# A recommender tower on one core: the last two tiles of one embedding table by a one-hot product on TensorE in place of two gathers

## The chip, the core and the metric

One core of a Trainium2 chip runs the kernel. The metric is the device time in microseconds of one execution, from the program's start to its end. TensorE is called PE, VectorE DVE, ScalarE ACT, GpSimd POOL and SyncE SP in the rows.

## The reference

For 512 samples, 26 embedding rows of 128 numbers are looked up (nine tables of 1000 rows, eight of 1250, table 20 among them, eight of 12500, one of 125000). With the dense features they make 27 vectors per sample; all 351 dot products of two different vectors, with the dense features in front and behind, go through a perceptron.

```python
e = jnp.stack([tbl_0[ids[:, 0]], ..., tbl_25[ids[:, 25]]], axis=1)
combined = jnp.concatenate([dense_features[:, None, :], e], axis=1)      # 512 x 27 x 128
interactions = jnp.einsum('bfd,bgd->bfg', combined, combined)
z = jnp.concatenate([dense_features, interactions[:, iu, ju]], axis=1)   # iu, ju: upper triangle
h = jnp.concatenate([z, dense_features], axis=1)
h = jnp.maximum(h @ W_top1 + b_top1, 0.0)    # 607 -> 512
h = jnp.maximum(h @ W_top2 + b_top2, 0.0)    # 512 -> 256
y = h @ W_top3                               # 256 -> 1
```

## The kernel before

The 512 samples are four tiles of 128 (`TILES`). The kernel builds `xt`, the 27 vectors of every sample with the 128 dimensions on the partitions, and then multiplies each sample's 27 columns with themselves.

The columns come in three ways. **One-hot products**: the nine tables of 1000 rows (`ONEHOT_FEATURES`) are loaded whole, eight rows to each of 125 partitions. ScalarE rounds a table to `table_hi` (float32r) and writes the rounded values a second time into PSUM (`high`, which lies in the banks `mps`); VectorE subtracts these from the table to get `table_lo`. VectorE compares the ids with the row numbers (`onehot`, a ring of 8), and PE multiplies `table_hi` and `table_lo` with each one-hot step (L665, L666). The tables are taken in five units, the first of one table, the others of two. The last unit is computed for tiles 0 and 1 first, and for tiles 2 and 3 in the eight stages `("rest", k)`. **Sixteen tables by gathers**: GpSimd issues 64 indirect DMAs (L351), each of 8 samples x 16 tables, into a ring of 32 buffers `rows`; PE transposes four such chunks as one `("group", g)` (L694) into one of two PSUM banks, and ScalarE copies them to `xt` (L391). Groups 4 t to 4 t + 3 belong to tile t. **The single table 20**: four gathers of 128 samples each (L344), ahead of the 64 on GpSimd; four transposes (L689), one copy (L399).

The rest of the program is in one list, `STAGES`, which PE follows in order, and ScalarE and VectorE with it, each taking what is its own: `("part", t, g)` are 32 of a tile's 128 small products of 27 columns (L731, the columns of one sample; a float32 product is two weight loads and two matmuls, so the trace shows 64); `("z", t)` is the transposing of the products on VectorE (L568) and the picking of the pairs; `("pairs", t)` their transposes on PE (L748); `hidden1`, `hidden2` and `output` the perceptron (L770 and L774, L796, L806), through the two banks of `mps`. The last tile's stages are cut finer at the end. SP issues the loads; a table waits until the buffer of the table four before it has been split (`lo_ready`), and the weights stand behind the tables.

```python
for t in range(TILES):
    nc.gpsimd.indirect_dma_start(single_rows[:, t, :], None, single_table, ...)
pool.wait_ge(row_of_ready, 1)
for c in range(N_CHUNKS):
    if c >= ROWS_RING:
        pool.wait_ge(xps_filled, chunk_item(c - ROWS_RING) + 1)
    nc.gpsimd.indirect_dma_start(rows[:, c % ROWS_RING, :], None, sixteen_tables, ...)
```

Of the kernel before, what the change touches and what calls it, by code (L numbers as in the profile page):

```python
# [5 lines left out]
BATCH, DIM = 512, 128  # L6
# [13 lines left out]
SINGLE = 20  # L20
SIXTEEN = [3, 4, 5, 7, 12, 13, 14, 1, 2, 9, 10, 11, 16, 17, 19, 0]
# [16 lines left out]
def slot_of(n):  # L38
# [33 lines left out]

STAGES = [("rest", 0), ("rest", 1), ("part", 0, 0), ("rest", 2), ("part", 0, 1), ("group", 4), ("rest", 3),
          ("rest", 4), ("part", 0, 2), ("rest", 5), ("group", 5), ("rest", 6), ("part", 0, 3), ("z", 0), ("rest", 7),
          ("group", 6), ("group", 7),
          ("part", 1, 0), ("part", 1, 1), ("pairs", 0), ("hidden1", 0, 0), ("part", 1, 2), ("hidden1", 0, 1),
          ("part", 1, 3), ("z", 1), ("hidden1", 0, 2), ("hidden1", 0, 3), ("group", 8), ("hidden2", 0, 0), ("hidden2", 0, 1),
# [16 lines left out]
for what, g, *last in STAGES:  # L94
    if what == "group":
        XPS_ITEMS.append(("group", g * CHUNKS_PER_GROUP, CHUNKS_PER_GROUP))
    elif what == "rest" and g == ROWS_PER_PART - 1:
        XPS_ITEMS.append(("rest",))
    elif what == "last group" and not last[0]:
        XPS_ITEMS += [("group", g * CHUNKS_PER_GROUP, CHUNKS_PER_GROUP - 1),  # L100
                      ("group", (g + 1) * CHUNKS_PER_GROUP - 1, 1)]
# [25 lines left out]
def build(nc, dense, gather_ids, onehot_ids, tables, single_table, sixteen_tables, w_dense, w_pairs, b1, w2, b2, w3, out):  # L127
# [6 lines left out]
    with ExitStack() as ctx:  # L134
# [6 lines left out]
        gidx = sb("gidx", [P, TILES + N_CHUNKS], i32)  # L141
# [6 lines left out]
        single_rows = sb("single_rows", [P, TILES, DIM])  # L148
# [45 lines left out]

        high = mps[0:ROW_PARTS].rearrange("p h c -> p (h c)")
# [9 lines left out]
        single_gathered = sem("single_gathered")  # L205
        gathered = {i: sem(f"gathered{i}") for i, item in enumerate(XPS_ITEMS) if item[0] == "group"}
# [44 lines left out]
        REST_ITEM = XPS_ITEMS.index(("rest",))  # L251
# [48 lines left out]
        def _(sp):  # L300
# [21 lines left out]
            sp.dma_start(w2_sb[:], w2).then_inc(weights_loaded, 16)  # L322

# [5 lines left out]
        def _(pool):  # L329
# [3 lines left out]
                           channel_multiplier=ROWS_PER_PART).then_inc(iota_made, 1)  # L333
            nc.gpsimd.memset(ident[:], 0.0).then_inc(masks_cleared, 1)
# [8 lines left out]
            for t in range(TILES):  # L343
# [12 lines left out]
        def _(act):  # L356
# [27 lines left out]
            def copy_xps(i):  # L384
# [13 lines left out]
                elif item[0] == "single":  # L398
                    nc.scalar.copy(xt[:, :, :, SINGLE_SLOT], home[:, 0].rearrange("d (t b) -> d t b", b=P)).then_inc(xps_copied, 1)  # L399
# [26 lines left out]
            before += 1  # L426

# [446 lines left out]
```

## Time and profile before

| | |
|---|---|
| median of 3 runs | 106.66 us (106.34 to 107.16) |
| the profiled execution | 105.67 us |
| its span, first to last instruction | 103.9 us |
| mean granted clock of PE | 0.967 |
| PE busy | 92.1 us, 89% |
| GpSimd busy | 69.0 us, 66% |
| VectorE busy | 52.3 us, 50% |
| ScalarE busy | 47.9 us, 46% |

A share of busy time is an average over the span. Matmuls overlap, so a PE that is busy is not at its peak. GpSimd's time between two gathers is not counted as busy. The profiled execution's time is the span and 1.77 us around it.

### The profile page before, as it was taken

What the parts mean: (1) busy time and instruction counts of PE and PEld (TensorE: products, weight loads), DVE (VectorE), ACT (ScalarE), POOL (GpSimd) and SP (SyncE); (2) the same over time, 40 slices, a digit from 0 to 9 for tenths busy, and PEclk for the clock granted to TensorE, in tenths of its full rate; (3) what the DMA queues carried; (4) which work ended last, traced back from release to release, by engine and by line L of the source; (5) the groups of instructions that cost most, each with busy time, mean ns of one, the idle gap of its engine ahead of it and who ended that gap; (6) DMA issues with size and microseconds to landing.
All of it is one profiled execution on the core that took longest, in us unless ns stands there. A gap on an engine that the chain in (4) does not pass through costs nothing.

```text
span 103.9 us, 3361 instructions
## 1 busy us (share of the span) xinstructions
PE 92.1 (89%) x1489; PEld 76.1 (73%) x1489; DVE 52.3 (50%) x98; ACT 47.9 (46%) x78; POOL 69.0 (66%) x78
## 2 busy tenths in 40 slices
PE   0499949999999999999997599999999998968992
PEld 0117817788888888999885498998898997824970
DVE  5568969989879998930043203611107220107311
ACT  4289699675984974520146010541235122224030
POOL 5777777778778777777777777777777777700000
PEclk9999995899999999999999957999999999999999
DMA  1799999989999962122222122222222212210000
GB/s 34 205 247 249 216 226 225 232 211 241 230 250 234 215 205 76 46 50 60 58 54 57 50 57 55 52 50 55 52 63 60 63 54 57 51 32 0 0 6 1
DMA packets 4799, 11.38 MB, mean 109 GB/s; under 512 B 1935, under 2 KB 1935, under 8 KB 4784
## 3 DMA queue, kind: packets, MB, share of 16 engines
q1 hardware_dynamic: 2590, 6.68, 26.0%
q0 software_dynamic: 2176, 4.46, 17.8%
q8 instruction: 12, 0.20, 0.9%
q10 hardware_dynamic: 18, 0.02, 0.1%
q14 instruction: 3, 0.02, 0.1%
HBM read 11.15 MB, written 0.00 MB: 107 GB/s over the span
## 4 chain that ended last, share of the span: by engine, by line
PE 66%; DMA 12%; POOL 6%; issue 5%; ACT 4%; DVE 3%; SPq 2%; DVEq 0%
PE xps L665 10%; PE xps L666 9%; DMA table<-tbl 8%; POOL rows L351 6%; PE gps L731 6%; PE mps L774 6%; PE xps L694 6%; PE mps L796 6%; PE gps L665 5%; PE gps L666 5%; PE xps L731 4%; PE gps L786 3%; DMA rows<-sixteen_tables,row_of 2%; PE mps L770 2%; DMA gidx<-gather_ids 2%
## 5 line engine op out<-in xcount | busy, mean ns | idle before, releaser
L351 POOL DMA_INDIRECT rows<-sixteen_tables,row_of x64 | 63.3, 989 | 19.5 <-issue 18.3
L550 DVE TENSOR_SCALAR onehot<-ids_sb,row_id 125x1024 fp32r<-125x1024 int16 (+1 forms) x40 | 25.4, 696 | 1.5 <-ACT ids_sb L362 1.5
L665 PE MATMUL xps<-onehot,table_hi 125*128 125x512 f32 (+1 forms) x48 | 18.2, 389 | 1.4 <-ACT ids_sb L362 1.4
L666 PE MATMUL xps<-onehot,table_lo 125*128 125x512 f32 (+1 forms) x48 | 17.4, 372 | 0.0
L391 ACT COPY xt<-xps 128x512 f32<-128x512 f32 (+2 forms) x17 | 9.3, 570 | 15.2 <-PE xps L694 15.2
L598 DVE TENSOR_SCALAR h<-mps,b_sb 128x128 f32<-128x128 f32 x10 | 3.5, 349 | 20.5 <-PE mps L774 12.9
L665 PEld LDWEIGHTS xps<-onehot,table_hi 125*128 125x128 f32 x48 | 9.7, 202 | 3.5 <-ACT ids_sb L362 1.9
L535 DVE TENSOR_TENSOR table_lo<-table,mps 125x1024 fp32r<-125x1024 f32 (+1 forms) x9 | 10.4, 1159 | 2.9 <-ACT mps L382 2.9
L774 PE MATMUL mps<-pairs_t,wp 117*128 117x128 f32 x72 | 10.9, 290 | 0.4 <-DVE pairs_t L587 0.4
L666 PEld LDWEIGHTS xps<-onehot,table_lo 125*128 125x128 f32 x48 | 9.6, 201 | 1.4
L694 PE MATMUL xps<-ident,rows 128*128 128x128 f32 x64 | 9.5, 277 | 1.0 <-DMA rows<-sixteen_tables,row_of 1.0
L665 PE MATMUL gps<-onehot,table_hi 125*128 125x512 f32 (+1 forms) x32 | 10.3, 342 | 0.0
L774 PEld LDWEIGHTS mps<-pairs_t,wp 117*128 117x128 f32 x72 | 9.6, 203 | 0.7 <-DVE pairs_t L587 0.6
L666 PE MATMUL gps<-onehot,table_lo 125*128 125x512 f32 (+1 forms) x32 | 10.1, 336 | 0.0
L382 ACT CAST mps<-table 125x1024 fp32r<-125x1024 f32 (+1 forms) x9 | 8.8, 977 | 2.4 <-DVE table_lo L535 2.4
L379 ACT CAST table_hi<-table 125x1024 fp32r<-125x1024 f32 (+1 forms) x9 | 9.3, 1030 | 0.8 <-DMA table<-tbl 0.8
L452 ACT ACTIVATE h<-mps,b_sb 128x128 f32<-128x128 f32 x10 | 3.7, 367 | 12.1 <-PE mps L774 10.2
L694 PEld LDWEIGHTS xps<-ident,rows 128*128 128x128 f32 x64 | 7.2, 141 | 2.5 <-issue 1.4
L731 PE MATMUL xps<-xt 128*27 128x27 f32 x512 | 6.8, 199 | 1.8 <-issue 1.1
L796 PE MATMUL mps<-h,w_sb 128*128 128x128 f32 x64 | 8.3, 279 | 0.1
L568 DVE STREAM_TRANSPOSE z<-gps 128x288 f32<-128x288 f32 x6 | 2.4, 455 | 11.4 <-PE gps L731 11.4
L731 PEld LDWEIGHTS xps<-xt 128*27 128x27 f32 x512 | 5.7, 111 | 3.3 <-issue 1.5
(71 smaller groups left out, 112.9 us busy)
## 6 DMA issues: line engine op xcount, KB each, us to landing
table<-tbl SPq DMA_DIRECT2D x8, 480.0 KB
rows<-sixteen_tables,row_of POOLq DMA_INDIRECT x64, 4.9
wp<-w_pairs SPq DMA_DIRECT2D x1, 702.0 KB
wd<-w_dense SPq DMA_DIRECT2D x1, 512.0 KB, 9.5
w_sb<-w SPq DMA_DIRECT2D x1, 512.0 KB
table<-tbl SPq DMA_DIRECT2D x2, 240.0 KB
dense_t<-dense SPq DMA_DIRECT2D x1, 256.0 KB, 9.8
table<-tbl SPq DMA_DIRECT2D x8, 20.0 KB
```

The source lines that it names most:

```text
L351: nc.gpsimd.indirect_dma_start(rows[:, c % ROWS_RING, :], None, sixteen_tables, bass.IndirectOffsetOnAxis(ap=row_of[:, c:c + 1], axis=0),) ...
L379: nc.scalar.copy(table_hi[:, n % SPLIT_RING, first:], table[:, n % TABLE_RING, first:]).then_inc(hi_ready, 1)
L382: nc.scalar.copy(high[:, first * DIM:].bitcast(f32r), table[:, n % TABLE_RING, first:]).then_inc(high_ready, 1)
L391: nc.scalar.copy(xt[:, t].rearrange("d (s q) m -> d q s m", q=Q)[:, q:q + nq, :, SIXTEEN_SLOT:SIXTEEN_SLOT + 16], home[:, 0, 0:item[2] * P ...
L535: nc.vector.tensor_tensor(table_lo[:, n % SPLIT_RING, first:], table[:, n % TABLE_RING, first:], high[:, first * DIM:].rearrange("p (k d) ...
L550: nc.vector.tensor_scalar(onehot[:, step % ONEHOT_RING, 0:width], ids_of(u), row_id[:, k:k + 1], None, ALU.is_equal).then_inc(onehot_dve, 1)
L665: nc.tensor.matmul(o, table_hi[:, r, k, :], ids, start=(k == 0 and (x == 0 or u < LAST_UNIT)), stop=False)
L666: last = nc.tensor.matmul(o, table_lo[:, r, k, :], ids, start=False, stop=(k == ROWS_PER_PART - 1 and (x > 0 or u < LAST_UNIT)))
L694: last = nc.tensor.transpose(home[:, 0, x * P:(x + 1) * P], rows[:, (item[1] + x) % ROWS_RING, :], ident[:])
L731: last = nc.tensor.matmul(products(t)[s * Q:s * Q + N_SLOTS, q // Q_PER_BANK, c:c + N_SLOTS], x, x, start=True, stop=True)
L774: last = nc.tensor.matmul(o, wp[:, c, cols], pairs_t[:, c, :], start=False, stop=(c == K_CHUNKS - 1))
L796: last = nc.tensor.matmul(o, w2_sb[:, k, n * P:(n + 1) * P], h1[:, k, 0:P], start=(k == 0), stop=(k == N1 - 1))
```

## The change

The ids of table 20 for the last two tiles (`LATE_TILES`) are no longer gathered. GpSimd issues two gathers of single rows in place of four, PE transposes two, ScalarE copies 256 columns of them. For the last two tiles the whole table of 1250 rows is loaded, ten rows to a partition (`LATE_PER_PART`), into two buffers of the table ring once table 6 is split; its 256 ids, as int16, are spread over the partitions by a DMA. ScalarE makes the high parts in three casts behind its copy of the last unit's columns, VectorE the low parts in two subtractions. VectorE makes ten one-hot steps of 256 columns, six behind the pairs of tile 0 and four behind `("hidden1", 0, 1)`, and PE ten times two products, `("late", 0)` to `("late", 4)` ahead of `("hidden2", 0, 0)` and the other five ahead of `("hidden2", 0, 1)`; ScalarE copies 256 columns. In the list of stages `("rest", 7)` stands ahead of `("z", 0)`, group 7 between the two first parts of tile 1, and group 8 behind `hidden2` of tile 0.

```diff
@@ the list of stages (PE, ScalarE and VectorE)
-          ("rest", 4), ("part", 0, 2), ("rest", 5), ("group", 5), ("rest", 6), ("part", 0, 3), ("z", 0), ("rest", 7),
-          ("group", 6), ("group", 7),
+          ("rest", 4), ("part", 0, 2), ("rest", 5), ("group", 5), ("rest", 6), ("part", 0, 3), ("rest", 7), ("z", 0),
+          ("group", 6), ("part", 1, 0), ("group", 7), ("late ids", 0, 6), ("part", 1, 1), ("pairs", 0), ("hidden1", 0, 0), ("part", 1, 2), ("hidden1", 0, 1), ("late ids", 6, 10),
...
+          ("late", 0), ("late", 1), ("late", 2), ("late", 3), ("late", 4), ("hidden2", 0, 0),
+          ("late", 5), ("late", 6), ("late", 7), ("late", 8), ("late", 9), ("hidden2", 0, 1), ("group", 8),
@@ SP, behind the weights
+            sp.dma_start(late_ids[:], late_single_ids.unsqueeze(0).to_broadcast([P, LATE_TILES * P])).then_inc(late_ids_loaded, 16)
+            sp.wait_ge(lo_ready, 7)
+            rows_of = single_table.rearrange("(p k) d -> p k d", k=LATE_PER_PART)
+            sp.dma_start(late_table[0:ROW_PARTS_MAIN], rows_of[0:ROW_PARTS_MAIN]).then_inc(late_loaded, 16)
+            sp.dma_start(late_table[ROW_PARTS_MAIN:], rows_of[ROW_PARTS_MAIN:]).then_inc(late_loaded, 16)
@@ GpSimd
+            nc.gpsimd.iota(late_row_id_i[:], pattern=[[1, LATE_PER_PART]], base=0,
+                           channel_multiplier=LATE_PER_PART).then_inc(iota_made, 1)
...
-            for t in range(TILES):
+            for t in range(SINGLE_TILES):
                 nc.gpsimd.indirect_dma_start(
@@ ScalarE
+            act.wait_ge(late_loaded, 32)
+            act.wait_ge(xps_filled, UNITS_ITEM[unit_of(6)] + 1)
+            nc.scalar.copy(late_hi[:], late_table[:]).then_inc(late_high, 1)
+            act.wait_ge(lo_ready, N_ONEHOT)
+            nc.scalar.copy(high.bitcast(f32r), late_table[:, 0:ROWS_PER_PART].rearrange("p k d -> p (k d)")).then_inc(late_high, 1)
+            act.wait_ge(late_low, 1)
+            nc.scalar.copy(high[:, 0:(LATE_PER_PART - ROWS_PER_PART) * DIM].bitcast(f32r),
+                           late_table[:, ROWS_PER_PART:].rearrange("p k d -> p (k d)")).then_inc(late_high, 1)
@@ VectorE
+            for i, k in enumerate((slice(0, ROWS_PER_PART), slice(ROWS_PER_PART, LATE_PER_PART))):
+                dve.wait_ge(late_high, i + 2)
+                nc.vector.tensor_tensor(late_lo[:, k], late_table[:, k], high[:, 0:(k.stop - k.start) * DIM].rearrange(
+                    "p (k d) -> p k d", d=DIM), ALU.subtract).then_inc(late_low, 1)
+            def late_comparisons(first, end):
...
+                for k in range(first, end):
+                    nc.vector.tensor_scalar(late_hot[:, k], late_ids[0:ROW_PARTS], late_row_id[:, k:k + 1], None,
+                                            ALU.is_equal).then_inc(late_onehot, 1)
@@ PE
+            def late(k):
+                if k == 0:
+                    if xps_before[LATE_ITEM] is not None:
+                        pe.wait_ge(xps_copied, xps_before[LATE_ITEM] + 1)
+                    pe.wait_ge(late_high, 1)
+                    pe.wait_ge(late_low, 2)
+                pe.wait_ge(late_onehot, k + 1)
+                home = home_of(LATE_ITEM)[:, 0, 0:LATE_TILES * P]
+                nc.tensor.matmul(home, late_hi[:, k], late_hot[:, k], start=(k == 0), stop=False)
+                last = nc.tensor.matmul(home, late_lo[:, k], late_hot[:, k], start=False, stop=(k == LATE_PER_PART - 1))
```

PE, from group 6 to the first hidden layer of tile 0, before. Line L694 is a group's transposes, L731 a part, L748 the pairs' transposes.

```order
199 L694 MATMUL xps<-ident,rows 128x128 [waits gathered13,xps_copied]
200 L694 MATMUL xps<-ident,rows 128x128 x3
201 L694 MATMUL xps<-ident,rows 128x128 [waits gathered14,xps_copied]
202 L694 MATMUL xps<-ident,rows 128x128 x3
203 L731 MATMUL xps<-xt 27x27 [waits xps_copied]
204 L731 MATMUL xps<-xt 27x27 x31
205 L731 MATMUL xps<-xt 27x27 [waits xps_copied]
206 L731 MATMUL xps<-xt 27x27 x31
207 L748 MATMUL mps<-ident,pairs 117x128 [waits pairs_top]
208 L748 MATMUL mps<-ident,pairs 117x128 [waits pairs_ready,pairs_top] x2
```

The same place in the changed kernel, where these are the lines L768, L805 and L822.

```order
199 L768 MATMUL xps<-ident,rows 128x128 [waits gathered13,xps_copied]
200 L768 MATMUL xps<-ident,rows 128x128 x3
201 L805 MATMUL xps<-xt 27x27 [waits xps_copied]
202 L805 MATMUL xps<-xt 27x27 x31
203 L768 MATMUL xps<-ident,rows 128x128 [waits gathered14,xps_copied]
204 L768 MATMUL xps<-ident,rows 128x128 x3
205 L805 MATMUL xps<-xt 27x27 [waits xps_copied]
206 L805 MATMUL xps<-xt 27x27 x31
207 L822 MATMUL mps<-ident,pairs 117x128 [waits pairs_top]
208 L822 MATMUL mps<-ident,pairs 117x128 [waits pairs_ready,pairs_top] x2
```

Group 7 has moved from ahead of the first part of tile 1 to between its first two parts.

PE, around the second hidden layer of tile 0 (L796), before:

```order
220 L770 MATMUL mps<-dense_t,wd_sum 128x128 [waits mps_dve]
221 L774 MATMUL mps<-pairs_t,wp 128x128 x3
222 L694 MATMUL xps<-ident,rows 128x128 [waits gathered15,xps_copied]
223 L694 MATMUL xps<-ident,rows 128x128 x3
224 L796 MATMUL mps<-h,w_sb 128x128 [waits mps_act]
225 L796 MATMUL mps<-h,w_sb 128x128 [waits mps_dve]
226 L796 MATMUL mps<-h,w_sb 128x128 [waits mps_act]
227 L796 MATMUL mps<-h,w_sb 128x128 [waits mps_dve] x2
228 L796 MATMUL mps<-h,w_sb 128x128 x3
229 L748 MATMUL mps<-ident,pairs 117x128 [waits pairs_top,mps_act]
230 L748 MATMUL mps<-ident,pairs 117x128 [waits pairs_ready,pairs_top] x2
```

In the changed kernel, where that layer is L870 and the late product L746 and L747:

```order
220 L844 MATMUL mps<-dense_t,wd_sum 128x128 [waits mps_dve]
221 L848 MATMUL mps<-pairs_t,wp 128x128 x3
222 L746 MATMUL xps<-onehot,table_hi 128x256 [waits late_low,late_onehot,late_high,xps_copied]
223 L747 MATMUL xps<-onehot,table_lo 128x256
...
231 L747 MATMUL xps<-onehot,table_lo 128x256
232 L870 MATMUL mps<-h,w_sb 128x128 [waits mps_act]
...
235 L870 MATMUL mps<-h,w_sb 128x128 [waits mps_dve]
236 L746 MATMUL xps<-onehot,table_hi 128x256 [waits late_onehot]
...
245 L747 MATMUL xps<-onehot,table_lo 128x256
246 L870 MATMUL mps<-h,w_sb 128x128 [waits mps_dve]
247 L870 MATMUL mps<-h,w_sb 128x128 x3
248 L768 MATMUL xps<-ident,rows 128x128 [waits gathered16,xps_copied]
```

The late product stands ahead of each half of the layer, and the group that stood ahead of the layer stands behind it.

ScalarE, from the last copies of the one-hot units on, before. L396 copies a unit's columns, L391 a group's, L467 makes pairs.

```order
37 L391 COPY xt<-xps 128x8x4x16 [waits xps_filled] x2
38 L396 COPY xt<-gps 128x256x2 [waits xps_filled]
39 L391 COPY xt<-xps 128x8x4x16 [waits xps_filled,biases_loaded]
40 L391 COPY xt<-xps 128x8x4x16 [waits xps_filled]
41 L467 COPY pairs<-z 128x117 [waits z_ready]
42 L467 COPY pairs<-z 128x65 [waits z_ready]
43 L396 COPY xt<-xps 128x256x2 [waits xps_filled]
```

In the changed kernel these are L423, L418 and L507; L461 to L465 are the late casts.

```order
37 L418 COPY xt<-xps 128x8x4x16 [waits xps_filled] x2
38 L423 COPY xt<-gps 128x256x2 [waits xps_filled]
39 L461 CAST table_hi<-table 125x1280 [waits xps_filled,late_loaded]
40 L463 CAST mps<-table 125x1024 [waits lo_ready]
41 L465 CAST mps<-table 125x256 [waits late_low]
42 L418 COPY xt<-xps 128x8x4x16 [waits xps_filled,biases_loaded]
43 L418 COPY xt<-xps 128x8x4x16 [waits xps_filled]
44 L423 COPY xt<-xps 128x256x2 [waits xps_filled]
45 L507 COPY pairs<-z 128x117 [waits z_ready]
46 L507 COPY pairs<-z 128x65 [waits z_ready]
```

The three casts stand ahead of two groups' copies, and the copy of the rest's columns has moved ahead of the pairs.

## Rows read from the trace of the kernel before

**Rows 1.** the page: PE's busy time, share and instructions; below, GB/s in 40 slices
```profile
PE 92.1 (89%) x1489; PEld 76.1 (73%) x1489; DVE 52.3 (50%) x98; ACT 47.9 (46%) x78; POOL 69.0 (66%) x78
...
GB/s 34 205 247 249 216 226 225 232 211 241 230 250 234 215 205 76 46 50 60 58 54 57 50 57 55 52 50 55 52 63 60 63 54 57 51 32 0 0 6 1
```

**Rows 2.** the chain that ended last, in order of time (start us, us, what)
```profile
24.82 0.44 PE xps L689 x4
...
52.15 0.12 PE xps L666
...
88.73 2.57 DMA rows<-sixteen_tables,row_of
...
91.44 0.52 PE xps L694 x3
```

**Rows 3.** who PE waited for from 41 to 92 us (total, times, longest)
```profile
PE xps L731 <- issue: 1.1, 1, 1.1
PE xps L694 <- DMA rows<-sixteen_tables,row_of: 1.0, 2, 0.5
...
PE xps L731 <- ACT xt L396: 0.3, 1, 0.3
```

**Rows 4.** timeline of GpSimd (start us, us, engine, line, operation)
```profile
5.67 1.18 POOL L344 DMA_INDIRECT single_rows<-tbl,gidx  x1 [0.31 <-issue]
...
8.40 0.94 POOL L351 DMA_INDIRECT rows<-sixteen_tables,row_of  x1 [0.30 <-issue]
```

**Rows 5.** busy time of each engine in two stretches (stretch, length, engines, PEclk, DMA)
```profile
41.00:54.00 13.00, 12.98 (x335) 12.10 (x334) 4.57 (x9) 3.70 (x6) 9.95 (x11) 1.00 0.22 54
...
61.00:62.00 1.00, 1.00 (x15) 0.96 (x5) 0.00 (x0) 0.00 (x0) 0.81 (x1) 0.50 0.26 66
```

**Rows 6.** timeline of PE around the last unit's products
```profile
47.09 0.39 PE L665 MATMUL xps<-onehot,table_hi 125*128 125x256 f32 x1
...
47.77 0.74 PE L731 MATMUL gps<-xt 128*27 128x27 f32 x64
```

**Rows 7.** timeline of ScalarE
```profile
45.47 0.65 ACT L396 COPY xt<-gps 128x512 f32<-128x512 f32 x1 [2.60 <-PE gps L666]
...
54.56 0.62 ACT L396 COPY xt<-xps 128x512 f32<-128x512 f32 x1
```

**Rows 8.** groups by shape (busy us, mean ns, idle before)
```profile
L535 DVE TENSOR_TENSOR table_lo<-table,mps 125x1024 fp32r<-125x1024 f32 x8 | 9.7, 1217 | 2.6 <-ACT mps L382 2.6
...
L379 ACT CAST table_hi<-table 125x1024 fp32r<-125x1024 f32 x8 | 8.7, 1082 | 0.8 <-DMA table<-tbl 0.8
...
L550 DVE TENSOR_SCALAR onehot<-ids_sb,row_id 125x512 fp32r<-125x512 int16 x8 | 3.3, 481 | 1.5 <-ACT ids_sb L362 1.5
```

**Rows 9.** timeline of VectorE
```profile
58.66 0.56 DVE L587 COPY pairs_t<-mps 117x384 f32<-117x384 f32 x1 [3.08 <-PE mps L748]
```

**Rows 10.** timeline of PE from group 6 on
```profile
53.91 1.04 PE L694 MATMUL xps<-ident,rows 128*128 128x128 f32 x8
55.23 1.48 PE L731 MATMUL xps<-xt 128*27 128x27 f32 x123 [0.28 <-ACT xt L396]
57.86 0.24 PE L731 MATMUL xps<-xt 128*27 128x27 f32 x5 [1.15 <-issue]
58.03 0.59 PE L748 MATMUL mps<-ident,pairs 128*117 128x128 f32 x3
...
61.63 1.49 PE L774 MATMUL mps<-pairs_t,wp 117*128 117x128 f32 x6
...
65.25 0.83 PE L774 MATMUL mps<-pairs_t,wp 117*128 117x128 f32 x6
...
86.33 0.88 PE L731 MATMUL xps<-xt 128*27 128x27 f32 x64
...
89.16 0.74 PE L731 MATMUL xps<-xt 128*27 128x27 f32 x64
```

**Rows 11.** the page: the DMA queue that carries instructions
```profile
q8 instruction: 12, 0.20, 0.9%
```

More of the change, by code:

```diff
@@ L20 @@
 SINGLE = 20
+LATE_TILES, LATE_PER_PART = 2, 10
+SINGLE_TILES = TILES - LATE_TILES
 SIXTEEN = [3, 4, 5, 7, 12, 13, 14, 1, 2, 9, 10, 11, 16, 17, 19, 0]
@@ L98 @@
         XPS_ITEMS.append(("rest",))
+    elif what == "late" and g == LATE_PER_PART - 1:
+        XPS_ITEMS.append(("late",))
     elif what == "last group" and not last[0]:
@@ L192, in ids_out, with late_view @@
             return ids_home[piece][0]
+        def late_view(parts):
+            return parts[:, 1:3].rearrange("p r k d -> p (r k) d")[:, 0:LATE_PER_PART]
+        late_table, late_hi, late_lo = late_view(table), late_view(table_hi), late_view(table_lo)
+        late_hot = onehot[:].rearrange("p r b -> p (r b)")[:, 0:LATE_PER_PART * LATE_TILES * P].rearrange(
+            "p (k b) -> p k b", k=LATE_PER_PART)
         high = mps[0:ROW_PARTS].rearrange("p h c -> p (h c)")
@@ L249, in chunk_item @@
             return next(i for i, item in enumerate(XPS_ITEMS) if item[0] == "group" and item[1] <= c < item[1] + item[2])
-        REST_ITEM = XPS_ITEMS.index(("rest",))
+        REST_ITEM, LATE_ITEM = XPS_ITEMS.index(("rest",)), XPS_ITEMS.index(("late",))
         def onehot_made(step):
@@ L476, in _ @@
             for stage, t, *n in STAGES:
-                if stage == "group" or (stage, t) == ("rest", ROWS_PER_PART - 1):
+                if stage == "group" or (stage, t) in (("rest", ROWS_PER_PART - 1), ("late", LATE_PER_PART - 1)):
                     groups(1)
@@ L614, in _ @@
             for stage, t, *n in STAGES:
-                if stage == "z":
+                if stage == "late ids":
+                    late_comparisons(t, n[0])
+                elif stage == "z":
                     interactions(t)
@@ L686, in fill_xps @@
                 elif item[0] == "single":
-                    pe.wait_ge(single_gathered, 16 * TILES)
-                    for t in range(TILES):
+                    pe.wait_ge(single_gathered, 16 * SINGLE_TILES)
+                    for t in range(SINGLE_TILES):
                         last = nc.tensor.transpose(home[:, 0, t * P:(t + 1) * P], single_rows[:, t, :], ident[:])
@@ L817, in _ @@
                     rest(t)
+                elif stage == "late":
+                    late(t)
                 elif stage == "part":
```

36 lines of the change are left out of this document (27 added, 9 removed).

## The prediction

> **What bounds the kernel now.** I read the page first. TensorE is busy for 89% of the span [rows 1], but that is an average, and the question is which wait ends last in the stage that sets the end. The chain of waits, followed back from the end, runs over PE work until it meets something else [rows 2]: the first three transposes of the last group start at 91.44 us, and what released them is a gather that took 2.57 us from its issue to landing, issued at 88.73. Behind it stands GpSimd, gather after gather. So the last 10 us hang on GpSimd. The reader should then ask by how much, in the waits of PE between 41 and 92 us [rows 3]: PE lost only 1.0 us to gathers there (two waits), 1.1 us to "issue", 0.3 us to a copy of ScalarE. In other words PE is nearly as late as GpSimd. Two bounds lie 1.0 us apart: take gathers away, and at most that 1.0 us comes back before PE is the bound.
>
> GpSimd's rows [rows 4] show one gather after another, of 0.94 to 1.18 us with 0.30 us ahead of each. Four gathers of single rows stand first; two of them go, and those two reach from 5.67 to 8.40, so every later one may start 2.7 us earlier. The ring of 32 buffers doesn't stop that: the gather that starts last needs a buffer read by group 7, which PE transposes at about 54 us.
>
> **The change part by part.** The profiled execution took 105.67 us, of which the span is 103.9; the sum is made against it. The median of the runs is 106.66, 0.99 us above it, and I add the change's difference to that median.
>
> Gathers. Two fewer, 2.7 us on GpSimd. The one that released PE at 91.31 lands at about 88.6. PE's two waits [rows 3] go, and the last chunk's transpose no longer waits its 0.05: -1.05 us. What is late next is PE itself, which is why the other 1.7 us are not worth anything.
>
> Single transposes. Two of four go: the four take 0.44 us on the chain [rows 5], so -0.22 us at 25 us, on PE's path, which stays busy without a gap (12.98 of the 13 us from 41 to 54 [rows 5]).
>
> The late product. Ten steps of two 256-column products are 20 products. The same kind stands in the last unit at 0.12 us from one to the next [rows 2]: 20 x 0.12 = 2.40 us. Their insertion costs more than their streaming: four such products between two parts take from 47.09 to 47.77 us [rows 6], 0.68 where 0.48 is streaming, so 0.20 us for going in and out. The product stands in two pieces, 0.40 us. Sum +2.80 us, all of it on PE where PE has no gap to hide it in (of its waits from 41 to 92 us, [rows 3] has all but one of 0.4 us, and none stands between 60 and 87). Bounds: 2.4 (nothing for switching) and 3.4 (20 products as dear as those four, 5 x 0.68).
>
> ScalarE's late copies. After the copy at 45.47 us [rows 7] ScalarE now has three casts: 1280 wide, 1024 wide, 256 wide. A 1024-wide one takes 1.08 us [rows 8], so 1.3, 1.0 and 0.4 us, and between the last two it waits for VectorE's subtraction, 1.22 us [rows 8]. They end at about 46.1 + 1.3 + 1.0 + 1.2 + 0.4 = 50.0 us. Queued behind them are the copies of groups 4 and 5. Group 4 is transposed before 49 us, so its copy comes almost a microsecond later than it could, but PE needs it only for group 6's bank, at 53.9 us [rows 10]. I cost this at nothing; its cover is those 3.9 us. It holds if the late table has landed by 46 us. SP issues it once table 6 has been split, at 32.4 us, behind weights that are in flight until about 39 us (traffic falls from 205 to 76 GB/s in the slice from 39 us on [rows 1]); 0.64 MB of table and 0.07 MB of ids at about 200 GB/s are 3.6 us more, so it ends near 43 us and is visible near 45.
>
> VectorE's comparisons. A 512-wide one takes 0.48 us [rows 8], so a 256-wide one some 0.3 to 0.48: six are 1.8 to 2.9 us behind z's pairs, where VectorE waits 3.08 us for PE, until 58.66 [rows 9]; four stand ahead of tile 1's z, 1.2 us or more, and may delay it by some tenths, while PE, with the late product and a hidden layer ahead, asks for its pairs microseconds later. Nothing.
>
> The order around the last unit. ScalarE now copies the rest's columns before z's pairs. Before, that copy waited behind the pairs and ran at 54.56 [rows 7], and PE waited for it until 55.23 [rows 10]. Now it can start when the rest is filled (group 6's transposes followed at 53.91, so with the 0.22 about 53.85), ends 0.6 later, and PE starts the first part of tile 1 at about 54.55: 0.68 us earlier. But 1.5 us into those parts stands the pause: 123 of 128 product pairs, then 1.15 us in which PE waits for nothing that the profile shows, then 5 pairs [rows 10]. I take it for the supply of PE's instructions. One DMA queue carries instructions, 12 packets, 0.20 MB [rows 11]; PE has 2 x 1489 instructions [rows 1], so a packet holds about 250, and the two parts are 256 instructions in 1.5 us, the densest stretch of the program. Counted back 256 from the pause, the boundary lies 10 instructions before the parts, in the groups that start at 53.91, at about 54.2 us; from there to the end of the pause (57.86) are 3.7 us. If that is the latency of a packet, then in the changed order the same boundary (4 instructions are gone ahead of it, and group 7's 8 now stand between the parts) falls into the first instructions of the first part, at 54.6; the next packet is there at 54.6 + 3.7 = 58.3, and three pairs are left instead of five. So the pause swallows the 0.68 us, the 0.22 of the transposes and group 7's time, and the pairs of tile 0 start at about 58.35 where they started at 58.03: +0.3 us for all that stands ahead of them. Bounds: -1.3 (no pause: 54.55, plus two parts and group 7, 2.2 us, is 56.75) and +0.9. The value is taken by the pause, since the stretch stays as dense.
>
> Here the Trainium skill says the same of the unit and the opposite of its price. By its page "Runtime: NRT & Kernel Launch", section "Instruction fetch mechanics", instructions come in blocks of 256, fetched by the sequencer's own queue, and the cost of crossing a block is "mostly hidden". The trace agrees on the block (12 packets for 2978 instructions) and shows 1.15 us that were not hidden. By the page the order would bring the pairs of tile 0 to 56.75, by the row to 58.35.
>
> The clock. PE runs at its lower level (1.2 GHz, granted 0.50) from about 60.1 to 63.5 us (one of these microseconds is in [rows 5]), after the stretch with the pause and two short waits. Six products of a hidden layer take 1.49 us there and 0.83 at full clock [rows 10], 0.66 us lost; 3.4 us at half the level lose at most 1.7, and I take 1.5. As the pause stays, I leave the clock as it is.
>
> Sum: -1.05 (gather waits) + 0.3 (all ahead of tile 0's pairs, the single transposes among it) + 2.8 (late product) = +2.05 us. That is 107.7 us against the profiled 105.67, and 106.66 + 2.05 = **108.7 us** against the median. Check from the other side: PE comes to the last group at 91.44 - 0.96 + 0.3 + 2.8 = 93.6 us, and its gather has landed by 88.6; the chain should not touch GpSimd any more after the first tiles.
>
> **The rivals.**
> Faster: the pause does not come back, since group 7's 8 slower instructions stand between the parts. Then the pairs of tile 0 start at 56.75, 1.6 us before my figure, and with less idle time there the clock stays up, another 1.5 us: 108.7 - 3.1 = 105.6, and 105.4 if the 0.2 at each insertion is not paid. For it: fetch and execution overlap differently in every order. Against it: the changed order asks for 256 instructions in 2.2 us after the boundary. The densest stretch from boundary to boundary that shows no pause lies in the two parts at 86.33 and 89.16 and what is between them [rows 10], and it took 3.2 us. The rival holds if a packet is there within 2.1 us of the boundary. 0.10.
> Half of that: the pause stays and only the clock's fall doesn't come (107.2), or the pause shrinks to nothing and the clock falls all the same (107.1). The fall follows idle time, and the changed order has about as much. 0.17.
> The late work is cheap: PE's modelled ends hide slack at hidden1 and hidden2, where it waits for VectorE's or ScalarE's h behind group 8, and the late product fills it. PE shows no wait there, so at most 1 us: 107.5. 0.07.
> Slower still: the late table lands late and ScalarE stands in front of the copies that PE needs. Its block is 3.8 us after landing, then two copies of 0.6 us; from a landing at 48.9 us on, each microsecond delays the first part of tile 1 by one. That asks for less than 70 GB/s where 200 are usual. Or a second pause: the 40 new instructions move every later boundary; a pause like the first plus its clock is 2 to 3 us: 111. Together 0.11.
> It doesn't do what it says: if GpSimd's two gathers were not the first in its row, the ring could hold it back; it is two of the first four, so no.
>
> **How the numbers follow.** A measurement of this kernel can tell about 1% from no change, that is below 105.6 and above 107.7 us. The forecast (107.9 to 109.7) has 0.55 and is slower; so are the 0.11 of the slower rivals. Of the faster rival's 0.10, 0.07 fall below 105.6 and 0.03 above. The half cases, 0.17, and the cheap late product, 0.07, lie within 1%. Faster 0.07, same 0.27, slower 0.66. For 8 in 10 the range must leave out the fast rival and the slow ones: 106.6 to 109.8 us.
>
> **What would show each step.** The last group's transposes follow PE work, with no wait for a gather. GpSimd's last gather starts near 87.3 us on the old clock of the span. 20 late products span 2.8 us around hidden2 of tile 0. The pause stands three pairs before the end of the second part, ending near 58.3, and the granted clock falls after it. ScalarE's third late cast ends near 50 us. The prediction is wrong if the pairs of tile 0 start before 57 us, if the clock doesn't fall after them, or if PE still waits for gathers at the end.

## The result, and the profile after

The changed kernel takes 105.22 us (median of six runs, 104.63 to 105.86), the kernel before 106.66 us in the six runs beside it (106.34 to 107.19). The ratio is 0.9875, with a 95% interval of 0.9835 to 0.9915: the change is 1.3 us faster, where 2.05 us slower had been forecast. The profiled execution took 105.06 us, its span 103.2. Here and below a time is the median over all of a kernel's executions, and a ratio goes by those within 1.5% of its fastest.

The page of the changed kernel, answering to [rows 1] and [rows 11]: busy times with shares of the span and instructions, PE's granted clock in tenths, the instruction queue, and the chain that ended last by engine.

```profile
PE 92.0 (89%) x1507; PEld 76.0 (74%) x1507; DVE 57.2 (55%) x111; ACT 50.1 (49%) x82; POOL 67.5 (65%) x77
...
PEclk9999999999999999999999999999999999999999
...
q8 instruction: 12, 0.20, 0.8%
...
PE 76%; DMA 9%; ACT 5%; issue 3%; DVE 2%; SPq 2%
```

PE was at its upper level (2.4 GHz, granted 1.0) in the whole span. In the execution of the kernel before it had fallen to 0.50 twice, its mean was 0.967. GpSimd is not in the chain any more. The timeline of PE from group 6 to the second tile's pairs, answering to [rows 10] (start, us, engine, line, operation, wait before it):

```profile
53.37 0.76 PE L805 MATMUL xps<-xt 128*27 128x27 f32 x64 [0.28 <-ACT xt L423]
54.05 0.66 PE L768 MATMUL xps<-ident,rows 128*128 128x128 f32 x4
54.64 0.81 PE L805 MATMUL xps<-xt 128*27 128x27 f32 x61
56.68 0.24 PE L805 MATMUL xps<-xt 128*27 128x27 f32 x3 [1.24 <-issue]
56.85 0.58 PE L822 MATMUL mps<-ident,pairs 128*117 128x128 f32 x3
...
60.19 0.83 PE L848 MATMUL mps<-pairs_t,wp 117*128 117x128 f32 x6
...
63.46 0.36 PE L746 MATMUL xps<-onehot,table_hi 125*128 125x256 f32 x1
...
64.73 1.05 PE L870 MATMUL mps<-h,w_sb 128*128 128x128 f32 x8
65.54 0.36 PE L746 MATMUL xps<-onehot,table_hi 125*128 125x256 f32 x1
...
66.81 1.05 PE L870 MATMUL mps<-h,w_sb 128*128 128x128 f32 x8
67.71 0.60 PE L768 MATMUL xps<-ident,rows 128*128 128x128 f32 x4
68.14 0.49 PE L822 MATMUL mps<-ident,pairs 128*117 128x128 f32 x3
...
90.89 0.49 PE L768 MATMUL xps<-ident,rows 128*128 128x128 f32 x3
```

The pause stands three pairs before the end of the second part. Six products of a hidden layer take 0.83 us at 60.19 where a row of [rows 10] had 1.49. The late product stands in two pieces, each 1.27 us from its first product to hidden2 (63.46 to 64.73, 65.54 to 66.81): 2.54 us. The last group's three transposes start at 90.89 and wait for nothing; in [rows 2] they started at 91.44, behind a gather.

ScalarE and VectorE, answering to [rows 7] and [rows 9], show the late table's three casts and the ten comparisons:

```profile
44.66 1.25 ACT L461 CAST table_hi<-table 125x1280 fp32r<-125x1280 f32 x1
45.81 1.01 ACT L463 CAST mps<-table 125x1024 fp32r<-125x1024 f32 x1
48.11 0.38 ACT L465 CAST mps<-table 125x256 fp32r<-125x256 f32 x1 [1.29 <-DVE table_lo L603]
...
54.55 1.80 DVE L612 TENSOR_SCALAR onehot<-late_ids,late_row_id 125x256 fp32r<-125x256 int16 x6
...
61.32 1.26 DVE L612 TENSOR_SCALAR onehot<-late_ids,late_row_id 125x256 fp32r<-125x256 int16 x4
```

And GpSimd, answering to [rows 4]: two single gathers, then the ring at once, and the last gather of the kernel.

```profile
4.85 0.94 POOL L371 DMA_INDIRECT single_rows<-tbl,gidx  x1 [0.31 <-issue]
6.10 1.25 POOL L378 DMA_INDIRECT rows<-sixteen_tables,row_of  x1 [0.30 <-issue]
...
88.20 0.94 POOL L378 DMA_INDIRECT rows<-sixteen_tables,row_of  x1 [0.30 <-PE xps L768]
```

Where the 0.7 us between the two spans came from, by the same place of the program in both traces. The pairs of tile 0 start 1.18 us earlier (56.85 against 58.03 in [rows 10]). The second tile's pairs start at 68.14 in both: behind tile 0's pairs the late product takes 2.54 us and the clock that doesn't fall gives 1.3 back. From there to the last group 0.55 us are gained, PE's 1.0 us of waits for gathers [rows 3] less some small waits, and 0.15 by the end. Of the 1.18 us, all are there before the last unit ends: what begins at 47.09 in [rows 6] begins at 45.64 here. Unit 1 starts 0.5 us earlier (15.18 against 15.69), since ScalarE could start on its table at 11.86 where it was 12.37, and the early stretch at the lower clock is missing. The windows of both kernels show it (stretch, length, busy us of PE, PEld, DVE, ACT and POOL with instructions, PEclk, DMA share, GB/s). The changed kernel:

```profile
15.00:20.00 5.00, 4.82 (x21) 4.02 (x22) 5.00 (x9) 4.53 (x5) 3.96 (x4) 1.00 1.00 227
...
60.00:64.00 4.00, 4.00 (x92) 3.84 (x93) 2.91 (x9) 0.81 (x3) 3.08 (x4) 1.00 0.27 61
```

The kernel before:

```profile
15.00:20.00 5.00, 4.32 (x12) 3.50 (x13) 5.00 (x8) 4.98 (x6) 3.84 (x4) 0.66 0.99 224
...
60.00:64.00 4.00, 4.00 (x138) 3.49 (x137) 0.35 (x1) 0.37 (x1) 3.09 (x4) 0.57 0.20 49
```

So one pair of traces seems to say: the change is faster since the clock did not fall. Of the change only the two missing gathers lie ahead of the stretch at 15 us, though, so a part of this may be the luck of one execution. The experiments were made to settle that.

### The profile page after: what moved, and what is told of

It reads as the page before. It is cut to its first block, busy times and chain, and to the rows that moved or that the text cites. A ratio compares the mean times of both kernels' runs of the same rounds, so it can differ in the third digit from the quotient of the medians.

```text
span 103.2 us, 3420 instructions
## 1 busy us (share of the span) xinstructions
PE 92.0 (89%) x1507; PEld 76.0 (74%) x1507; DVE 57.2 (55%) x111; ACT 50.1 (49%) x82; POOL 67.5 (65%) x77
## 4 chain that ended last, share of the span: by engine, by line
PE 76%; DMA 9%; ACT 5%; issue 3%; DVE 2%; SPq 2%
PE xps L724 10%; PE xps L725 9%; PE mps L848 8%; PE mps L870 8%; PE xps L768 7%; DMA table<-tbl 7%; PE xps L805 6%; PE gps L805 6%; PE gps L724 6%; PE gps L725 5%; PE mps L844 3%; PE gps L860 3%; DMA gidx<-gather_ids 2%; ACT xt L418 1%; PE xps L747 1%
## 5 line engine op out<-in xcount | busy, mean ns | idle before, releaser
L590 DVE TENSOR_SCALAR onehot<-ids_sb,row_id 125x1024 fp32r<-125x1024 int16 (+1 forms) x40 | 25.9, 708 | 1.5 <-ACT ids_sb L389 1.5
L724 PE MATMUL xps<-onehot,table_hi 125*128 125x512 f32 (+1 forms) x48 | 17.2, 367 | 1.2 <-ACT ids_sb L389 1.2
L725 PE MATMUL xps<-onehot,table_lo 125*128 125x512 f32 (+1 forms) x48 | 16.5, 354 | 0.0
L418 ACT COPY xt<-xps 128x512 f32<-128x512 f32 (+2 forms) x17 | 9.4, 567 | 10.9 <-PE xps L768 10.9
L724 PEld LDWEIGHTS xps<-onehot,table_hi 125*128 125x128 f32 x48 | 9.0, 188 | 3.0 <-ACT ids_sb L389 1.7
L848 PE MATMUL mps<-pairs_t,wp 117*128 117x128 f32 x72 | 10.2, 278 | 0.5 <-DVE pairs_t L644 0.4
L725 PEld LDWEIGHTS xps<-onehot,table_lo 125*128 125x128 f32 x48 | 9.1, 189 | 1.2
L768 PE MATMUL xps<-ident,rows 128*128 128x128 f32 x64 | 9.8, 278 | 0.0
L848 PEld LDWEIGHTS mps<-pairs_t,wp 117*128 117x128 f32 x72 | 9.0, 191 | 0.9 <-DVE pairs_t L644 0.6
L805 PE MATMUL xps<-xt 128*27 128x27 f32 x512 | 6.8, 192 | 2.2 <-issue 1.4
L870 PE MATMUL mps<-h,w_sb 128*128 128x128 f32 x64 | 8.5, 279 | 0.1
L805 PEld LDWEIGHTS xps<-xt 128*27 128x27 f32 x512 | 5.6, 104 | 3.7 <-issue 1.8
L768 PEld LDWEIGHTS xps<-ident,rows 128*128 128x128 f32 x64 | 7.3, 141 | 1.1 <-ACT xt L418 0.7
L870 PEld LDWEIGHTS mps<-h,w_sb 128*128 128x128 f32 x64 | 7.7, 191 | 0.4 <-issue 0.2
```

The lines of the kernel that those rows point to most:

```text
L418: nc.scalar.copy(xt[:, t].rearrange("d (s q) m -> d q s m", q=Q)[:, q:q + nq, :, SIXTEEN_SLOT:SIXTEEN_SLOT + 16], home[:, 0, 0:item[2] * P ...
L590: nc.vector.tensor_scalar(onehot[:, step % ONEHOT_RING, 0:width], ids_of(u), row_id[:, k:k + 1], None, ALU.is_equal).then_inc(onehot_dve, 1)
L724: nc.tensor.matmul(o, table_hi[:, r, k, :], ids, start=(k == 0 and (x == 0 or u < LAST_UNIT)), stop=False)
L725: last = nc.tensor.matmul(o, table_lo[:, r, k, :], ids, start=False, stop=(k == ROWS_PER_PART - 1 and (x > 0 or u < LAST_UNIT)))
L768: last = nc.tensor.transpose(home[:, 0, x * P:(x + 1) * P], rows[:, (item[1] + x) % ROWS_RING, :], ident[:])
L805: last = nc.tensor.matmul(products(t)[s * Q:s * Q + N_SLOTS, q // Q_PER_BANK, c:c + N_SLOTS], x, x, start=True, stop=True)
```

## The experiments

Two theories stood against each other. By the first, PE bounds both kernels, and the change is faster because its order takes clock falls or pauses away. By the second, GpSimd's row of gathers bounds the kernel before, by far more than the 1.0 us that the profiled execution showed, and the late product fills time in which PE would wait for it. Each kernel was timed against the kernel before on its own chip.

**The kernel before again**, no edit.

> The kernel before once more, unchanged, for the granted clock of each of its runs. Theory A (the change's edits keep the clock up): every run shows a mean clock near 0.967, the two falls of the profiled execution, and takes 106.3 to 107.2 us. Rival B (the falls are luck of one execution): several runs show 1.0 and take 104 to 105.5 us.

Measured: 106.7 us, ratio 1.0035 (0.9979 to 1.0091). Neither expectation came true: the clock varied, but its two executions at 1.0 took 106.23 and 106.49 us, not 104 to 105.5. In its trace PE waits 2.1 us for one gather, where [rows 3] had 1.0 for two. The waits of PE from 41 us on (total, times, longest), and PE's timeline at the gather:

```profile
PE xps L694 <- DMA rows<-sixteen_tables,row_of: 2.1, 1, 2.1
PE xps L731 <- issue: 0.9, 1, 0.9
...
88.08 0.63 PE L694 MATMUL xps<-ident,rows 128*128 128x128 f32 x4 [2.12 <-DMA rows<-sixteen_tables,row_of]
88.55 1.50 PE L796 MATMUL mps<-h,w_sb 128*128 128x128 f32 x8
```

Here unit 1 starts at 15.20 at full clock and tile 0's pairs at 56.65, in the kernel before. So the 1.18 us by which the changed kernel was ahead there in the first pair of traces need nothing of the change. PE's lead went into the longer wait for the gather. Behind that wait the clock fell (granted 0.50 from 89 to 92 us): eight products of the hidden layer take 1.50 us at 88.55, where they took 1.06 in the first trace. A wait for GpSimd can thus cost more than its own length.

The wait on which the forecast rested differs by a factor of two between two executions of one kernel. The mean granted clock differs too: over the 21 runs of the kernel before beside these it was 0.967, 0.984 or 1.0.

**The order alone.** The kernel before with the stage order of the change, without late work:

```
-  ... ("part", 0, 3), ("z", 0), ("rest", 7), ("group", 6), ("group", 7), ("part", 1, 0), ("part", 1, 1), ...
+  ... ("part", 0, 3), ("rest", 7), ("z", 0), ("group", 6), ("part", 1, 0), ("group", 7), ("part", 1, 1), ...
-  ("group", 8), ("hidden2", 0, 0), ("hidden2", 0, 1),
+  ("hidden2", 0, 0), ("hidden2", 0, 1), ("group", 8),
```

> The kernel before with the stage order of the change alone: rest 7 ahead of z 0, group 7 between the first parts of tile 1, group 8 behind hidden2 of tile 0; four single gathers, no late product. Theory A, order part: the second fall of the clock goes (gain 1.3 us on PE), but GpSimd's last gather still lands at 91.3 us, so the time is 105.9 to 106.7 us and PE waits 2 us or more for gathers. Rival: the order does nothing to the clock, 106.5 us, PE waits as before.

Measured: 106.9 us, ratio 1.0046 (0.9994 to 1.0097), with the pause 1.3 us long and a wait of 2.4 us for a gather, behind which the clock fell too (granted 0.50 from 89 to 91 us). The order is worth nothing that can be seen by itself.

**The change with the old order** of the last unit:

```
-  ("part", 0, 3), ("rest", 7), ("z", 0), ("group", 6), ("part", 1, 0), ("group", 7), ("late ids", 0, 6), ...
+  ("part", 0, 3), ("z", 0), ("rest", 7), ("group", 6), ("group", 7), ("part", 1, 0), ("late ids", 0, 6), ...
```

> The changed kernel with z 0 ahead of rest 7 and group 7 ahead of both parts, as before the change; late product and two gathers fewer stay. If the order is what keeps the clock up late, the fall after the pause returns and the time is 106.3 to 107 us. If the gain is in the early stretch and not in the order, 105.3 us.

Measured: 105.47 us, ratio 0.9895 (0.9838 to 0.9952), the same as the change within the intervals. With the run before this leaves the first theory only the clock.

**Two gathers fewer, and nothing in their place.** The kernel before without the lookup of table 20 for the last two tiles; their two transposes stay, on the rows of the first two tiles:

```
-            for t in range(TILES):
+            for t in range(2):
...
-                    pe.wait_ge(single_gathered, 16 * TILES)
+                    pe.wait_ge(single_gathered, 16 * 2)
...
-                        last = nc.tensor.transpose(home[:, 0, t * P:(t + 1) * P], single_rows[:, t, :], ident[:])
+                        last = nc.tensor.transpose(home[:, 0, t * P:(t + 1) * P], single_rows[:, t % 2, :], ident[:])
```

> The kernel before with two gathers of single rows fewer and nothing in their place: the rows of tiles 0 and 1 stand for those of tiles 2 and 3 as well, so the lookup of table 20 for the last two tiles is left out. By my sum the waits for gathers go and PE is the bound: 105.6 us (106.66 - 1.05). If fewer gathers at the start also bring the second table earlier and keep the clock up in the early stretch, PE is 1.4 us further ahead there: 104.2 us. If the clock stays up in both stretches, 103 us.

Measured: 104.18 us, ratio 0.9798 (0.9745 to 0.985). Two gathers fewer are worth 2.1 us (1.6 to 2.7), not 1.05. In its trace PE waits for no gather, with the clock fallen once (mean 0.983) and a pause of 1.3 us: with two gathers fewer PE is the later one in such an execution.

**The kernel before with 20 products more.** The late product's load on PE alone: ten steps of two products of 256 columns in two pieces around hidden2 of tile 0, on operands that are there anyway.

```
+            def extra_products():
...
+                for k in range(5):
+                    for part_of in (table_hi, table_lo):
+                        nc.tensor.matmul(home_of(i)[:, 0, 0:2 * P], part_of[:, 0, k, :], onehot[:, k, 0:2 * P],
+                                         start=True, stop=True)
...
+                if stage == "hidden2" and t == 0:
+                    extra_products()
```

> The kernel before with its four single gathers, and on PE 20 more products of 256 columns (old table parts and one-hot steps into a PSUM bank that the next group overwrites), ten ahead of each half of hidden2 of tile 0: PE's share of the change without the rest. PE's time for them is 2.5 us. As I predicted (PE is 1.0 us behind GpSimd's bound), they cost 1.5 us: ratio 1.014. If PE's lag in the profiled execution was its falls of the clock, and GpSimd bounds most executions by 2.1 to 2.4 us, they cost 0.1 to 0.5 us: ratio 1.001 to 1.005.

Measured: 106.61 us, ratio 1.0009 (0.9974 to 1.0045, so between 0.3 us less and 0.5 us more). Its timeline of PE:

```profile
63.91 0.37 PE L817 MATMUL xps<-onehot,table_hi 125*128 125x256 f32 x1
...
65.18 1.05 PE L796 MATMUL mps<-h,w_sb 128*128 128x128 f32 x8
65.99 0.36 PE L817 MATMUL xps<-onehot,table_hi 125*128 125x256 f32 x1
...
67.27 1.05 PE L796 MATMUL mps<-h,w_sb 128*128 128x128 f32 x8
...
89.12 0.63 PE L694 MATMUL xps<-ident,rows 128*128 128x128 f32 x4 [1.79 <-DMA rows<-sixteen_tables,row_of]
...
94.36 0.30 PE L694 MATMUL xps<-ident,rows 128*128 128x128 f32 x1 [0.91 <-DMA rows<-sixteen_tables,row_of]
```

The pieces take 1.27 + 1.28 = 2.55 us of PE, as in the change, and the time stands still. After them PE still waits 2.7 us for gathers. This is the second theory as plainly as it can be had: in the kernel before, PE has room for the late product. One thing could dim it. The clock stayed at 1.0 in nine of its twelve runs, in only two of the 29 runs of the kernel before on that chip, so a part of the room might be made by the added work itself. At clock 1.0 alone the medians are 106.59 us with the 20 products and 106.42 without (two runs), so little of it can be.

**The change with 20 products more**, the same edit, but around hidden2 of tile 1, where the expectation says tile 0.

> The changed kernel with 20 products of 256 columns more, ten ahead of each half of hidden2 of tile 1 (old table parts and one-hot steps into a bank that the next group overwrites). If PE bounds the changed kernel they cost their 2.5 us: ratio to before 1.010 to 1.012, where the same 20 cost the kernel before nothing (1.0009). Rival (slack at these places in both): below 0.995.

Measured: 106.88 us, ratio 1.0007 (0.9964 to 1.005), where the changed kernel beside it has 0.9842. So the same products that cost nothing before cost 1.65% after (0.0165 between the ratios, with some 0.006 either way), 1.8 us of their 2.5. They stand at 78 to 82 us here and at 64 to 67 in the run above. Both places lie ahead of where the kernel before waited for its gathers (87.70 and 91.44 in its first trace), so the place should not make the difference. The trace has no wait for a gather.

**The change with 18 of its 20 late products left out** (their sum then lacks nine of ten rows of each partition):

```
+                if k < LATE_PER_PART - 1:
+                    return
```

> The changed kernel with the last of the ten late steps alone: 18 of the 20 late products, nine tenths of the last two tiles' lookup in table 20, are left out on PE; all else stays. They span 2.2 us of PE. If PE alone bounds the changed kernel, 2.2 us go: ratio 0.967. If the gathers come next after about 1.4 us, it is 0.975 and PE waits for the last group's gather. If PE has slack, 0.9875.

Measured: 103.21 us, ratio 0.969 (0.9619 to 0.9761, four runs). Against the change (0.9842 to 0.9875) that is 1.6 to 2.0 us for about 2.3 us of products, uncertain by 0.8 us, and a wait of 0.3 us for a gather comes back. From both sides, PE bounds the changed kernel, and GpSimd stands close behind.

**The change again**, no edit.

> The changed kernel once more, on the chip of the runs beside it: ratio 0.985 to 0.990, clock 1.0 in most runs, no wait of PE for a gather in the last stage.

Measured: 104.96 us, ratio 0.9842 (0.98 to 0.9883). The expectation that PE waits for no gather did not come true. Two rows of its timeline of PE, the end of the pause and the last transpose:

```profile
55.80 0.24 PE L805 MATMUL xps<-xt 128*27 128x27 f32 x3 [0.41 <-issue]
...
91.81 0.30 PE L768 MATMUL xps<-ident,rows 128*128 128x128 f32 x1 [0.94 <-DMA rows<-sixteen_tables,row_of]
```

The same pause was 1.24 us in the first trace and 0.41 here, 0.8 us less on PE, and a wait of 0.94 for a gather takes its place. The two bounds now lie within a microsecond.

**The pause moved.** The change with 140 waits on a semaphore that has long been reached, ahead of PE's first product, to move the instructions' boundaries:

```
+            for _ in range(140):
+                pe.wait_ge(iota_made, 1)
```

> The changed kernel with 140 waits that are already met put ahead of PE's first product, where PE idles for 3 us; they are 70 instructions and move every boundary of 256 instructions 70 ahead in the work. If the pause of 1.2 us is the supply of instructions, it leaves the two parts, shrinks below 0.4 us or vanishes, and the time falls by up to 1.2 us against the changed kernel: ratio to the kernel before 0.976 to 0.980 (the changed kernel's 0.9875 less 0.9 to 1.1%). Rival: the pause belongs to those products or to something they wait for; it stays three pairs before the end of the second part, ratio 0.9875.

Measured: 107.77 us, ratio 1.0085 (1.0053 to 1.0118). The waits themselves took until 8.77 us, so the run does not show the gain that it was made for. But the pause is gone from the two parts, as it should be if it goes with the boundary, and the clock was 1.0 or 0.999 in all twelve runs. The timeline of PE at its start and around the two parts:

```profile
8.77 0.58 PE L776 MATMUL gps<-oh_ids,pick 9*128 9x512 f16 x1 [8.77 <-issue]
...
58.60 0.99 PE L807 MATMUL xps<-xt 128*27 128x27 f32 x64 [0.28 <-ACT xt L423]
59.52 0.66 PE L768 MATMUL xps<-ident,rows 128*128 128x128 f32 x4
60.11 0.87 PE L807 MATMUL xps<-xt 128*27 128x27 f32 x64
60.90 0.59 PE L824 MATMUL mps<-ident,pairs 128*117 128x128 f32 x3
```

**Busy before unit 1, in the kernel before.** Six products of 512 columns in the idle time ahead of unit 1. They move the boundaries by 13 instructions.

```
+                    pe.wait_ge(ids_ready, 4)
+                    for _ in range(6):
+                        nc.tensor.matmul(xps[:, 1:2].rearrange("p o b -> p (o b)"), pick[:, 0, :], oh_ids[:], start=True, stop=True)
```

> The kernel before with six products of 512 columns into a free PSUM bank in PE's idle time ahead of unit 1, so that the clock does not fall there. If PE's clock costs the kernel before time, it gains up to 1 us: ratio 0.99. If GpSimd is the bound, ratio 1.00 whatever the clock does, and PE's wait for the last gather grows.

Measured: 106.43 us, ratio 0.9979 (0.9941 to 1.0017). Its trace has the clock at 0.999 and a pause of 0.15 us in place of 1.15, and PE gives most of what it gains to a gather:

```profile
54.66 1.46 PE L734 MATMUL xps<-xt 128*27 128x27 f32 x117 [0.28 <-ACT xt L396]
56.27 0.29 PE L734 MATMUL xps<-xt 128*27 128x27 f32 x11 [0.15 <-issue]
...
87.50 0.63 PE L694 MATMUL xps<-ident,rows 128*128 128x128 f32 x4 [2.60 <-DMA rows<-sixteen_tables,row_of]
```

PE's waits for gathers are 3.7 us in all there. PE was ready for this gather at 84.90, 2.3 us earlier than in the first trace of the kernel before (87.20), and the span is 0.3 us shorter (103.6 against 103.9): a faster PE makes the kernel before hardly faster. The ratio is no test of the clock, since the edit held it at 1.0 in only two of the ten runs. These took 105.47 and 105.58 us, the eight at 0.984 a median of 106.47, so up to 0.9 us may hang on the clock; with two runs that stays open.

**The same six products in the change.**

> The changed kernel with six products of 512 columns in PE's idle time ahead of unit 1; they are 12 instructions and one wait, so every boundary of 256 lies 13 instructions earlier in the work, where the next packet has more time to arrive. If PE is the bound now and the pause is the supply, the pause shrinks from 1.24 us to under 0.5 and the time falls by 0.8 to 1.2 us against the changed kernel: ratio to before 0.976 to 0.980. Rival (the gathers are next at once): 0.985.

Measured: 105.51 us, ratio 0.9879 (0.9836 to 0.9921). This missed what was expected, 0.976 to 0.980. In its trace the pause is 1.35 us long, not shorter. It stands nine pairs before the end, six earlier than in the change, as the twelve instructions added ahead of it make six pairs. Unit 1 starts at 16.45, 1.27 us later than in the first trace of the change. The traced execution took 107.66 us, the slowest of the seven, with the clock fallen behind the pause, so it doesn't stand for the others. Moving a boundary a few instructions does not shorten the pause reliably.

**The clock, by kernel.** The runs list each execution's mean granted clock. On two chips a kernel with the change was timed beside the kernel before, and the executions at 1.0 (or 0.999) can be compared alone, all of them counted:

| clock 1.0 only, median us | first of these chips | last chip |
|---|---|---|
| kernel before | 106.23 (11 runs) | 106.06 (6 runs) |
| with the change | 104.79 (old order, 4 runs) | 104.91 (4 runs) |
| difference | -1.44 | -1.15 |

At full clock in both, the change is still worth 1.15 to 1.44 us, so the gain is no gift of the clock. At 0.984 the kernel before took 106.79 us on the last chip (nine runs), 0.7 more than at 1.0. The changed kernel has only two executions at 0.984 there (106.55 and 106.70) and one in its first six (105.86), too few to say what a fall costs it.

## Why the prediction was wrong

**The step that failed** is "What is late next is PE itself, which is why the other 1.7 us are not worth anything", with the two bounds put 1.0 us apart. The runs showed in its place that GpSimd's row bounds the kernel before by about 2 us: two gathers fewer gained 2.1 us, and 20 products more on PE (2.55 us) cost nothing. From the step followed that two gathers are worth 1.05 us and that the late product lies on the path in full. In other executions PE waited 2.1 us (the kernel before again), 2.4 (the order alone), 3.7 (busy before unit 1), and 2.7 with the late product's load already on it. The 1.0 us was the remainder of a PE that had been slowed in that one execution: by the comparison of the traces 0.5 us by a later table, some 0.7 by the early fall of the clock (1.45 less 0.5 and the 0.22 of the transposes) and 1.3 by the late one. The late fall stood in [rows 5], and the mean clock of 0.967 holds both. The prediction read the late one as a fixed part of the path, not as time that GpSimd's row hid; the early one it didn't name.

**Gathers.** Forecast -1.05. Measured with nothing in their place: -2.1 us. How much of that is the wait and how much the clock's fall behind it was not separated. GpSimd's gain was sized about rightly: 2.3 us at its first gather of the ring (6.10 against 8.40 in [rows 4]), 1.8 at its last in the first trace (88.20), 2.7 in the second (87.31, where 87.3 was forecast).

**The single transposes.** Their 0.44 us stand in [rows 2], not in [rows 5], as the prediction says; no run measured the 0.22 alone.

**The late product.** Forecast 2.80 within 2.4 to 3.4, measured 2.54: the switching cost 0.07 us a piece and not 0.20. What failed is that all of it counts. In the kernel before it costs 0.0 (-0.3 to +0.5); put on a kernel that already has the change, 1.8. In the sum it is what remains between two gathers fewer (-2.1, and -0.2 for the two transposes) and the change (-1.3 to -1.7): 0.6 to 1.0 us.

**The pause.** The place was right: three pairs before the end, by counting 256 instructions. Its end was put 3.7 us behind the boundary; in the changed kernel it came 3.3 us (53.37 to 56.68) and 2.4 us (53.43 to 55.80) behind. The Trainium skill (page "Runtime: NRT & Kernel Launch", section "Instruction fetch mechanics") calls the cost of crossing such a block "mostly hidden". At this place the traces agree only in part: the pause lasted between 0.15 us (busy before unit 1) and 1.35 us (busy in the change). In the kernel before it is followed by waits for gathers, so most of it costs nothing there.

**What stands ahead of tile 0's pairs.** Forecast 58.35, measured 56.85. The difference is not in the order but ahead of it: 1.45 us were there by the middle of the last unit, from an earlier table and the clock. Of that only the transposes' 0.22 had been forecast. The second trace of the kernel before, with its pairs at 56.65, shows that the base of 58.03 was a late one. Of the prediction's own three signs of being wrong two came true in the first trace, pairs before 57 us and a clock that doesn't fall; the third, a wait for a gather at the end, in the second trace only. From there to the pairs the forecast was +0.3 + 0.22 = +0.5, and measured are +0.27 (1.45 us ahead at 45.64, 1.18 ahead at 56.85).

**The clock.** "As the pause stays, I leave the clock as it is" missed: in both traces of the changed kernel the pause stayed and the clock did not fall, and five of the first six runs had a mean of 1.0. The half case, the pause with a steady clock, priced at 107.2, is what happened on PE in the first trace. Its time still missed by 2.0 us, since it stood on the same failed step.

**ScalarE and VectorE** were right. The late casts end at 48.5 (forecast 50.0), and group 4's copy follows them at 48.43 without a wait of PE for it. Six comparisons take 1.80 us, 0.30 each. The last gather releases nothing in the first trace, as was said.

**What stays open.** Why the clock stays up more often in the changed kernel (and with 20 products more in the old one) was not isolated. The length of the pause varies from 0.41 to 1.24 us between two executions of one kernel, for a cause that no run shows. That the pause is the supply of instructions is inferred from its place, which moved with the count of instructions each time; no trace shows the fetch itself. The kernel with 18 products left out is 1% faster than the one with two gathers fewer; their intervals touch (0.9619 to 0.9761 and 0.9745 to 0.985), and the clock was 1.0 in all runs of the one and in two of six of the other, but that this is the reason was not tried. No kernel that does all of the work beat the changed one.

## What to carry to other kernels

When two engines end close together, the distance between them in one profiled execution is not a constant: read it in several, and ask first whether something that varies from run to run, here the clock and the instruction supply, had slowed the one that seems nearly as late. A cheap way to measure slack is to add the planned load to the unchanged kernel: 20 more products at no cost said in one run what the trace's 1.0 us of waits had hidden. By these runs, work moved from a bounding engine to a fuller one can pay while the second engine's waits for the first, at its best clock, are longer than the work: 3.7 us of waits here (one trace) against 2.54 us of work.

## What the runs showed of the hardware

- The mean granted clock of one and the same kernel took three values, 0.967, 0.984 and about 1.0, from one execution to the next; the share of each differed by chip (1.0 in 11 of 21 runs of the kernel before on one, in 2 of 29 on another).
- 140 waits on a semaphore that had been reached long ago kept PE from its first product until 8.77 us, 4.7 us later than without them. The run as a whole lost 2.2 to 2.6 us against the change (1.0085 against 0.9842 to 0.9875).
- PE asked for 256 instructions in 2.1 us (changed kernel, 53.37 to 55.44) to 2.5 us (kernel before, 54.2 to 56.71) and then paused, in every traced kernel whose boundaries were moved by 13 instructions or less, for 0.15 to 1.35 us. From the point 256 instructions back to the end of the pause were 3.3 and 2.4 us in two traces of the changed kernel and about 3.7 in the one before (54.2 to 57.86).
- The pause moved with the count of instructions: with 12 more ahead of it, it stood six pairs earlier (from five to eleven before the end in the kernel before, from three to nine in the changed one). A pair is a weight load and a product.
- Behind waits of 2.1 and 2.4 us for a gather, PE's granted clock fell to 0.50 for a time (kernel before again, order alone); behind one of 2.6 us (busy before unit 1) it did not.
